# Second layer's queries and keys: high and low parts written by separate transfers; the experts' sum centred beside the root

## The chip, the cores and the metric

One Trainium2 chip, 8 NeuronCores, one launch. Each core computes 2 of the 16 sequences (256 tokens of 128 numbers each) and no core talks to another. The metric is the device time in microseconds of the slowest core. The engines are PE (TensorE), DVE (VectorE), ACT (ScalarE), POOL (GpSimd) and SP (SyncE, which here only issues DMAs).

## The reference

Two layers. Each takes the layer norm of its input (no gain) and adds an attention and a block with a mixture of experts. The changed code belongs to the second layer, L1: two attentions on the same normed input (`L1_attn`, and the one inside `L1_ffn`), then a mixture of eight experts.

```
x  = x + L0_attn(xn) + L0_ffn(xn)              # xn = layernorm(x)
xn = layernorm(x)
x  = x + L1_attn(xn) + L1_ffn(xn)

L1_attn: q, k, v = xn @ W.T + b;  softmax(q k^T * 8**-0.5) v;  @ Wo.T + bo     # 16 heads of 8
L1_ffn:  q, k, v = xn @ W;        the same attention;  @ Wo + bo
         out1 = (x + attn - mean) / sqrt(var + 1e-6) * ln1_g + ln1_b
         acc  = sum over the 2 best of 8 experts of gate * (gelu(out1 @ We1 + be1) @ We2 + be2)
         s    = out1 + acc
         return (s - mean(s)) / sqrt(var(s) + 1e-6) * ln2_g + ln2_b
```

## The kernel before

Tokens lie 128 to a tile, two tiles to a sequence. There are six attentions: 0 and 1 are L0's (one for each sequence), 2 and 4 are `L1_ffn`'s, 3 and 5 are `L1_attn`'s. There are four mixtures of experts: 0 and 1 of layer 0, 2 and 3 of layer 1. The order of the work on every engine is written out by hand in `ORDER` (L82): a word such as `most.16` is one step, and each engine runs its list in order, waiting on semaphores. A step that waits holds all that stands behind it on its engine.

**Queries and keys of the second layer.** For attentions 2 to 5, PE projects both into the PSUM bank `small` (`qk`, L999). ACT writes their rounded high part into `halves[:, :, 0, :]` (`high`, L605); DVE subtracts it from the projection and writes the rest, the low part, into `halves[:, :, 1, :]` (`low`, L1328). The tile `halves` is 128 partitions of four rows of 1 KB: query and key, high and low of each. SP then regroups them by head through DRAM. `put` (L473) waits for the low part and writes the whole of `halves`, 512 KB, to `by_head`. `copies` (L478) waits for that transfer and for POOL's `cleared`, and issues six DMAs of 128 KB each (L485): high, high, low into `ks` and high, low, high into `qs`. PE's `most` (L1007) takes raw scores from `ks` and `qs`; the first of an attention (`most.0`, `.8`, `.16`, `.24`) waits for all six copies, by a running count. DVE then takes row maxima (`take_most`, L1312), which come back as a fourth part of `qs` (`maxima`), and PE takes the shifted scores (`score`, L1021).

In SP's list the second sequence's part is `put.4 copies.4 put.5 copies.5`. In PE's list `most.16` stands behind `qk.5` and `fill.5` (ten matmuls on `eye` that compute nothing, L1102), and in front of `most.17 up.34 down.32`. DVE's list has `var_x1.2 norm_x1.2 low.4` there: the low part waits in line behind the norm of the mixture's input.

**The end of a mixture of the second layer.** When an expert's last product is added into `acc`, DVE runs `var_acc` (L1499: BATCH_NORM statistics, then `ve` = variance + 1e-6, L1216). POOL raises `ve` to the power -0.5 (`root`, L711, L715), which gives `rstd`. `norm_acc` (L1500) waits for it and runs four instructions: one for each tile that subtracts the mean and multiplies by `rstd` (L1223), one that multiplies by the gain (L1502), one that adds `res` (L1504). SP's `store` (L493) then writes the sequence out. At the very end DVE's list is `var_acc.3 add_o.5 norm_acc.3`; `add_o.5` adds the last attention's output to `res` (L1206).

Of the kernel before, what the change touches and what calls it, by code (L numbers as in the profile page):

```python
# [80 lines left out]

ORDER = {  # L82
    "sync": """
        put.2 copies.2 put.3 copies.3 maxima.2 maxima.3 put.4 copies.4 put.5 copies.5 maxima.4 maxima.5 store.0 store.1
    """,
    "tensor": """
        fill.10 turn_x.0 fill.2 q.0 v.0 k.0 turn_n1.0 k.1 q.1 spread.0 spread.1 fill.3 spread.2 fill.1 spread.3 fill.1
# [74 lines left out]
        take_most.23 split_most.4 take_most.24 take_most.25 add_b2.2 take_most.26 take_most.27 add.18 take_most.28  # L162
        take_most.29 add.19 take_most.30 take_most.31 split_most.5 add.20 add.21 divide.16 divide.17 divide.18 divide.19
        add_o.4 divide.20 var_x1.3 divide.21 norm_x1.3 take_logits.3 divide.22 router.3 add.22 compare.3 add.23 choose.3
        var_acc.2 norm_acc.2 add.24 add.25 add.26 add.27 add_b2.3 add.28 divide.23 add.29 add.30 add.31 var_acc.3
        add_o.5 norm_acc.3
    """,
    "gpsimd": """
        root.0 copy_wk.0 root.1 far.0 spread_copy.0 gain_n1.0 place.0 mask.0 mask.1 half_b1.0 root.2 mask.2 shift.0
# [38 lines left out]
def build(nc, a, out):  # L208
# [4 lines left out]
    with ctx:  # L213
# [6 lines left out]
        def signal(name, per=1):  # L220
            return Signal(semaphore(name), per)
# [136 lines left out]

        qk_proj, qk_high, qk_low, cleared, marked = (signal(n) for n in ("qk_proj", "qk_high", "qk_low", "cleared", "marked"))
        copies_landed, maxima_landed = signal("copies_landed", 16 * SPREAD_COPIES), signal("maxima_landed", 16)  # L360
        halves_out = signal("halves_out", 16)
        most_done, most_taken, most_split, most_turned, mostT_out = (
            signal(n) for n in ("most_done", "most_taken", "most_split", "most_turned", "mostT_out"))
        score_done = signal("score_done")
# [75 lines left out]
        def _(sp):  # L440
# [29 lines left out]
                    load_experts(sp, 1, which, half)  # L470
            y = out.rearrange("b (t p) d -> b p t d", p=P)

            def put(att):  # L473

                sp.wait_ge(qk_low.sem, qk_low.at(att - 2, 1))
                sp.dma_start(by_head[att - 2], halves[:, :, :, :].bitcast(f32)).then_inc(halves_out.sem, 16)

            def copies(att):  # L478

                sp.wait_ge(cleared.sem, cleared.at(att - 2, 1))  # L480
                sp.wait_ge(halves_out.sem, halves_out.at(att - 2, 16))
                for parts, which, kinds in ((ks, 1, (0, 0, 1)), (qs, 0, (0, 1, 0))):
                    for r, part in enumerate(kinds):
                        src = by_head[att - 2, :, which, part, :].rearrange("(m g) t -> m g t", g=G)
                        sp.dma_start(parts[r::PARTS, att % 2, :, :].bitcast(f32), src).then_inc(copies_landed.sem, 16)  # L485

            def maxima(att):

# [7 lines left out]
                sp.dma_start(y[b], X[:, b * T:(b + 1) * T, :]).then_inc(stored, 16)  # L496

            for what, i in work("sync"):
                if what == "put":
                    put(i)  # L500
                elif what == "copies":
                    copies(i)
                elif what == "maxima":
                    maxima(i)
                elif what == "store":
                    store(i)
# [3 lines left out]
        def _(act):  # L510
# [94 lines left out]
            def high(att):  # L605

                act.wait_ge(qk_proj.sem, qk_proj.at(att - 2, 1))
                if att > 2:

                    act.wait_ge(halves_out.sem, halves_out.at(att - 2, 0))  # L610
                if WEIGHTS_OF[att] == 2:
                    last = act.activation(halves[:, :, 0, :], small[:, :].rearrange("p (w l) -> p w l", w=2), ACT.Copy)
                else:
                    for which in range(2):
                        last = act.activation(halves[:, which, 0, :], small[:, which * L:(which + 1) * L], ACT.Identity,
                                              bias=bqk[:, which:which + 1])
                last.then_inc(qk_high.sem, 1)
# [567 lines left out]
        def _(v):  # L1185
            done = {dve: 0, rstd_ready: 0}

            def link(ins):

                done[dve] += 1  # L1190
                ins.then_inc(dve, 1)
                v.wait_ge(dve, done[dve])
# [135 lines left out]
            def low(att):  # L1328

                v.wait_ge(qk_high.sem, qk_high.at(att - 2, 1))  # L1330
                if WEIGHTS_OF[att] == 2:
                    last = v.tensor_tensor(halves[:, :, 1, :], small[:, :].rearrange("p (w l) -> p w l", w=2),
                                           halves[:, :, 0, :].bitcast(f32), ALU.subtract)
                else:
                    for which in range(2):
                        last = v.scalar_tensor_tensor(halves[:, which, 1, :], small[:, which * L:(which + 1) * L],
                                                      bqk[:, which:which + 1], halves[:, which, 0, :].bitcast(f32),
                                                      ALU.add, ALU.subtract)
                last.then_inc(qk_low.sem, 1)
                v.wait_ge(qk_low.sem, qk_low.at(att - 2, 1))  # L1340
                close()
# [84 lines left out]
            def batch(f):  # L1426
                return X[:, f % B * T:(f % B + 1) * T, :]

            def tiles(x_):
                return [x_[:, t, :] for t in range(T)]  # L1430

            FIRST_LOW = next(w for w in work("vector") if w[0] in ("q_low", "k_low"))
            for what, i in work("vector"):
# [63 lines left out]
                    add_product(o_proj, i, dst, dst)  # L1497
                elif what == "var_acc":
                    spread_of(tiles(acc[:, b]), 1e-6)  # L1499
                elif what == "norm_acc":  # L1500
                    link(norm(tiles(acc[:, b]), n1[:, b]))
                    link(v.tensor_tensor(n1[:, b], n1[:, b], row("L1_ffn_ln2_g"), ALU.mult))  # L1502

                    v.tensor_tensor(batch(i), res[:, b], n1[:, b], ALU.add).then_inc(out_ready.sem, 1)  # L1504
                elif what == "partial_max":
                    partial_max(i)
                elif what == "minus_max":
# [90 lines left out]
```

## Time and profile before

| what | us |
|---|---|
| time before, median of 3 (280.44 to 281.67) | 281.33 |
| the profiled execution's time | 282.46 |
| its span, slowest core (5) | 280.7 |
| spans of the eight cores | 276.3 to 280.7 |
| PE busy on core 5 | 257.7 (92% of the span) |
| DVE busy on core 5 | 189.9 (68%) |
| ACT busy on core 5 | 157.8 (56%) |
| POOL busy on core 5 | 62.2 (22%) |

All times inside the kernel are counted from the first instruction of the core. The execution's own time is 1.76 us more than the span of its slowest core. The order of reading is: the chain of work that ended last tells which waits lie on the path; the timeline around them tells which engine was idle and for whom; the same place on the other cores tells whether it is a matter of one core.

### The profile page before, as it was taken

To read this page: it belongs to the slowest core of one execution; us is meant where nothing else is said; L and a number is where in the kernel's file an instruction comes from. 1 tells how busy PE (TensorE), PEld (TensorE's weight loads), DVE (VectorE), ACT (ScalarE), POOL (GpSimd) and SP (SyncE) were. 2 spreads that over 40 slices of the span, in tenths; PEclk is the share of its full clock that TensorE was granted. 3 is DMA by queue.
4 is the path that set the end of the run, shared out by engine and by line. 5 is a ranking of instruction groups with operands and counts; after the bars stand their busy time and mean duration, and the time that the engine had idled before them with its cause. 6 is when DMAs were issued, how large, how long until landed. Compare 5 with 4: busy or idle time off the path is not lost.

```text
span 280.7 us, 6295 instructions; the slowest of 8 cores (276.3 to 280.7 us)
## 1 busy us (share of the span) xinstructions
PE 257.7 (92%) x2387; PEld 216.9 (77%) x2387; DVE 189.9 (68%) x474; ACT 157.8 (56%) x309; POOL 62.2 (22%) x70
## 2 busy tenths in 40 slices
PE   6478799999999989999999999989999999999991
PEld 4367678898978879868887876777788777989990
DVE  3388998997877668798999963458887114264224
ACT  2140258472742654768427687992335999992530
POOL 6276551341552332051000020400000003000000
PEclk9889799999999999999999999999999999999998
DMA  4889898000000000045100000131300000000000
GB/s 97 251 225 278 150 289 262 2 2 0 1 2 2 0 2 0 2 154 164 60 2 19 2 21 0 77 116 75 112 4 19 21 2 2 2 0 19 4 0 19
DMA packets 13516, 17.27 MB, mean 62 GB/s; under 512 B 2016, under 2 KB 8560, under 8 KB 13488
## 3 DMA queue, kind: packets, MB, share of 16 engines
q1 hardware_dynamic: 12688, 16.50, 20.5%
q10 hardware_dynamic: 800, 0.39, 0.5%
q8 instruction: 19, 0.31, 0.5%
q14 instruction: 9, 0.07, 0.1%
HBM read 14.00 MB, written 2.36 MB: 58 GB/s over the span
## 4 chain that ended last, share of the span: by engine, by line
PE 73%; DVE 10%; DMA 6%; ACT 4%; issue 3%; SPq 1%; POOL 1%; ACTq 1%; DVEq 0%; POOLq 0%
PE up_bank L1065 13%; PE down_bank L1084 10%; PE value_bank L1084 9%; PE score L1065 6%; PE score L916 5%; PE value_bank L983 4%; DMA wv<-in_L_attn_Wv 3%; PE small L848 3%; PE score L1017 3%; PE score L957 3%; PE value_bank L976 3%; PE score L1031 2%; PE score L903 2%; DVE pm L1276 2%; PE small L840 2%
## 5 line engine op out<-in xcount | busy, mean ns | idle before, releaser
L593 ACT ACTIVATE probs<-score 128x1024 f32<-128x1024 f32 x48 | 47.7, 1023 | 17.8 <-PE score L957 13.7
L1065 PE MATMUL up_bank<-hidT,w 128*128 128x256 f32 x176 | 46.9, 389 | 0.8 <-ACT half_up L568 0.4
L1316 DVE TENSOR_REDUCE most<-score 128x4 f32<-128x1024 f32 x32 | 38.1, 1221 | 5.3 <-PE score L1017 3.8
L715 POOL TENSOR_TENSOR rstd<-ve,half 128x2 f32<-128x2 f32 x12 | 8.6, 720 | 148.6 <-DVE ve L1216 148.5
L568 ACT ACTIVATE half_up<-up_bank,half_b 128x256 f32<-128x256 f32 x64 | 26.9, 474 | 24.4 <-PE up_bank L1065 22.1
L1065 PEld LDWEIGHTS up_bank<-hidT,w 128*128 128x128 f32 x176 | 30.2, 190 | 6.3 <-ACT half_up L568 1.8
L1084 PE MATMUL down_bank<-w,hT 128*128 128x128 f32 x256 | 32.9, 277 | 0.0
L1084 PE MATMUL value_bank<-w,hT 128*128 128x128 f32 x256 | 32.8, 277 | 0.0
L1084 PEld LDWEIGHTS down_bank<-w,hT 128*128 128x128 f32 x256 | 31.1, 192 | 1.5 <-issue 0.2
L1084 PEld LDWEIGHTS value_bank<-w,hT 128*128 128x128 f32 x256 | 30.9, 192 | 1.1
L1395 DVE SCALAR_TENSOR_TENSOR hT<-tanh_up,half_up 128x512 f32<-128x512 f32 x32 | 22.4, 705 | 3.7 <-ACT tanh_up L576 2.9
L1276 DVE TRANSPOSE_TENSOR_REDUCE pm<-score 128x16 f32<-128x512 f32 x32 | 22.1, 704 | 3.8 <-PE score L916 1.9
L751 POOL TENSOR_TENSOR shift<-nm,const 16x512 fp32r<-16x512 f32 x16 | 17.2, 1078 | 32.6 <-DVE nm L1289 32.3
L916 PE MATMUL score<-qx,toep 128*128 128x128 f32 x168 | 22.7, 275 | 0.0
L576 ACT ACTIVATE tanh_up<-half_up 128x512 f32<-128x512 f32 x32 | 20.2, 632 | 1.0
L916 PEld LDWEIGHTS score<-qx,toep 128*128 128x128 f32 x168 | 20.8, 191 | 0.0
L570 ACT ACTIVATE hT<-up_bank,b 128x256 f32<-128x256 f32 x24 | 10.0, 470 | 17.1 <-PE up_bank L1065 17.1
L1065 PE MATMUL score<-hidT,w 128*128 128x256 f32 x80 | 19.0, 381 | 0.0
L741 POOL TENSOR_TENSOR qm<-qs,const 128x1024 fp32r<-128x1024 f32 x8 | 16.0, 2003 | 9.6 <-PE score L916 9.2
L570 ACT ACTIVATE hT<-score,b 128x256 f32<-128x256 f32 x40 | 15.9, 485 | 3.9 <-PE score L1065 3.9
L983 PE MATMUL value_bank<-probs,vz 128*32 128x128 f32 x512 | 17.3, 276 | 0.2 <-DVEq L1419 0.2
L1065 PEld LDWEIGHTS score<-hidT,w 128*128 128x128 f32 x80 | 14.5, 191 | 1.8 <-issue 0.2
(174 smaller groups left out, 415.0 us busy)
## 6 DMA issues: line engine op xcount, KB each, us to landing
w<-in_L_ffn_w SPq DMA_DIRECT2D x2, 1024.0 KB, 11.5
w<-in_L_ffn_We SPq DMA_DIRECT2D x2, 1024.0 KB, 12.0
by_head<-halves SPq DMA_DIRECT2D x4, 512.0 KB, 2.9
ks<-by_head SPq DMA_DIRECT2D x12, 128.0 KB, 2.7
qs<-by_head SPq DMA_DIRECT2D x12, 128.0 KB, 2.7
qs<-mostT SPq DMA_DIRECT2D x4, 128.0 KB, 2.6
rows<-in_rows SPq DMA_DIRECT2D x1, 448.0 KB, 6.4
rows<-in_rows SPq DMA_DIRECT2D x1, 320.0 KB, 9.5
```

The lines of the kernel that those rows point to most:

```text
L568: last = act.activation(half_up[:, i % 2, ft % 2, :], src, ACT.Identity, scale=0.5, bias=half_b1[:, at])
L570: last = act.activation(hT[:, e % HIDDEN, ft, :], src, ACT.Gelu, bias=b1[:, 1, at])
L576: act.activation(tanh_up[:, i % 2, :, :], half_up[:, i % 2, :, :], ACT.Tanh).then_inc(tanh_done.sem, 1)
L593: act.activation(probs[:, x % KEPT, :], src[:, :], ACT.Exp, scale=SCALE).then_inc(probs_ready.sem, 1)
L751: pool.tensor_tensor(shift[0:16, k % 2, :, :], nm[:, k % 2, :].unsqueeze(1).broadcast_to((16, 16, 32)), const[0:16, EYE16:EYE16 + 16].unsq ...
L916: last = pe.matmul(view[:, :, m * RHO:(m + 1) * RHO], toep[:, at:at + P], qx[:, s // T % 2, :, l0:l0 + RHO], start=False, stop=True, skip_ ...
L983: last = pe.matmul(values_out[GD * n:GD * (n + 1), 0:P], vz[:, att % 2, kb, u, PAIR * (z % G) + e, :], p[:, at:at + P], start=u == kb == 0 ...
L1065: last = pe.matmul(hidden_bank(i)[:, (ft % 2) * L:(ft % 2 + 1) * L], w1[:, layer_of(f), e, ft * P:(ft + 1) * P], hidT[:, f % B, :], start= ...
L1084: last = pe.matmul(down_out[place][:, t * D:(t + 1) * D], hT[:, e % HIDDEN, ft, t * P:(t + 1) * P], w2[:, layer_of(f), e, ft, :], start=ft ...
L1276: last = v.tensor_reduce(pm[:, k % 2, kb * 16:(kb + 1) * 16], score_of(("scores", k))[:, kb * UH * U:(kb + 1) * UH * U].rearrange("p (b c) ...
L1316: v.tensor_reduce(most[:, att % 2, :, PAIR * jp:PAIR * jp + PAIR, g].rearrange("p t e -> p e t"), score_of(("most", m)).rearrange("p (e t ...
L1395: v.scalar_tensor_tensor(hT[:, e % HIDDEN, 2 * pair:2 * pair + 2, :], tanh_up[:, i % 2, :, :], 1.0, half_up[:, i % 2, :, :], ALU.add, ALU. ...
```

## The change

SP writes the two parts by two transfers. The high part is put (`put_high`) on ACT's signal, the low part (`put_low`) on DVE's, each with a semaphore of its own. `copies` becomes `copies_high` (four of the six DMAs) and `copies_low` (two). `copies_high` also waits, from attention 3 on, until all copies of the attention before have landed. ACT's `high` waits for the previous high transfer alone, and DVE's `low` gets a wait for the previous low transfer.

The end of a mixture gets a new DVE step, `centre_acc`, between `var_acc` and `norm_acc`: for each tile (sum - mean) * gain, which needs no `rstd`. `norm_acc` then does, for each tile, that times `rstd` plus `res`. In DVE's list the end becomes `var_acc.3 centre_acc.3 add_o.5 norm_acc.3`.

```diff
 "sync":
-  put.2 copies.2 put.3 copies.3 maxima.2 maxima.3 put.4 copies.4 put.5 copies.5 maxima.4 ...
+  put_high.2 put_low.2 copies_high.2 copies_low.2 put_high.3 put_low.3 copies_high.3 copies_low.3 maxima.2 maxima.3
+  put_high.4 put_low.4 copies_high.4 copies_low.4 put_high.5 put_low.5 copies_high.5 copies_low.5 maxima.4 ...
 "vector":
-  var_acc.2 norm_acc.2 add.24 ...  var_acc.3 add_o.5 norm_acc.3
+  var_acc.2 centre_acc.2 norm_acc.2 add.24 ...  var_acc.3 centre_acc.3 add_o.5 norm_acc.3

-            def put(att):
-                sp.wait_ge(qk_low.sem, qk_low.at(att - 2, 1))
-                sp.dma_start(by_head[att - 2], halves[:, :, :, :].bitcast(f32)).then_inc(halves_out.sem, 16)
+            def put(att, part, made, out_):
+                sp.wait_ge(made.sem, made.at(att - 2, 1))
+                sp.dma_start(by_head[att - 2, :, :, part, :], halves[:, :, part, :].bitcast(f32)).then_inc(out_.sem, 16)

-            def copies(att):
-                sp.wait_ge(cleared.sem, cleared.at(att - 2, 1))
-                sp.wait_ge(halves_out.sem, halves_out.at(att - 2, 16))
+            def copies(att, own, out_):
+                if own == 0:
+                    sp.wait_ge(cleared.sem, cleared.at(att - 2, 1))
+                    if att > 2:
+                        sp.wait_ge(copies_landed.sem, copies_landed.at(att - 2, 0))
+                sp.wait_ge(out_.sem, out_.at(att - 2, 16))
                 for parts, which, kinds in ((ks, 1, (0, 0, 1)), (qs, 0, (0, 1, 0))):
                     for r, part in enumerate(kinds):
-                        src = ...; sp.dma_start(...)
+                        if part == own:
+                            src = ...; sp.dma_start(...)

             def high(att):
-                    act.wait_ge(halves_out.sem, halves_out.at(att - 2, 0))
+                    act.wait_ge(highs_out.sem, highs_out.at(att - 2, 0))
             def low(att):
                 v.wait_ge(qk_high.sem, qk_high.at(att - 2, 1))
+                if att > 2:
+                    v.wait_ge(lows_out.sem, lows_out.at(att - 2, 0))

+                elif what == "centre_acc":
+                    g = rows[:, ROWS.index("L1_ffn_ln2_g"), :]
+                    for t in range(T):
+                        last = v.scalar_tensor_tensor(n1[:, b, t, :], acc[:, b, t, :], mv[:, t, 0:1], g, ALU.subtract, ALU.mult)
+                    link(last)
                 elif what == "norm_acc":
-                    link(norm(tiles(acc[:, b]), n1[:, b]))
-                    link(v.tensor_tensor(n1[:, b], n1[:, b], row("L1_ffn_ln2_g"), ALU.mult))
-                    v.tensor_tensor(batch(i), res[:, b], n1[:, b], ALU.add).then_inc(out_ready.sem, 1)
+                    done[rstd_ready] += 1
+                    v.wait_ge(rstd_ready, done[rstd_ready])
+                    for t in range(T):
+                        last = v.scalar_tensor_tensor(batch(i)[:, t, :], n1[:, b, t, :], rstd[:, t:t + 1], res[:, b, t, :],
+                                                      ALU.mult, ALU.add)
+                    last.then_inc(out_ready.sem, 1)
```

## Rows read from the trace of the kernel before

**Rows 1.** The page's chain that ended last, core 5: shares by engine.
```profile
PE 73%; DVE 10%; DMA 6%; ACT 4%; issue 3%; SPq 1%; POOL 1%; ACTq 1%; DVEq 0%; POOLq 0%
```

**Rows 2.** The chain in order of time, core 5: start us, us, what.
```profile
178.29 0.61 DVE halves L1332
...
178.92 2.93 DMA by_head<-halves
...
181.91 0.54 SPq L485
...
186.10 3.79 DMA qs<-by_head
```

**Rows 3.** Timeline, core 5: start, us, engine line op out<-in xcount [idle before <-releaser].
```profile
177.24 0.62 ACT L612 ACTIVATE halves<-small 128x512 fp32r<-128x512 f32 x1
...
187.17 1.33 PE L1102 MATMUL down_bank<-eye 128*128 128x128 f32 x10
...
187.79 0.82 ACT L570 ACTIVATE hT<-up_bank,b 128x256 f32<-128x256 f32 x2
...
190.02 0.51 PE L1017 MATMUL score<-ks,qs 32*128 32x256 f32 x8 [1.52 <-DMA qs<-by_head]
```

**Rows 4.** The same step `most.16` in the timelines of core 1 and core 6.
```profile
187.04 0.52 PE L1017 MATMUL score<-ks,qs 32*128 32x256 f32 x8 [0.58 <-DMA qs<-by_head]
187.89 0.51 PE L1017 MATMUL score<-ks,qs 32*128 32x256 f32 x8 [1.91 <-DMA qs<-by_head]
```

**Rows 5.** DMA issues, core 5: count, KB each, us to landing (whole run; 125 to 130).
```profile
out<-X SPq DMA_DIRECT2D x2, 128.0 KB, 1.9
...
by_head<-halves SPq DMA_DIRECT2D x1, 512.0 KB, 4.1
```

**Rows 6.** Busy time by stretch, core 5: PE, PEld, DVE, ACT, POOL, PEclk, DMA, GB/s.
```profile
189.00:190.00 1.00, 0.00 (x0) 0.01 (x1) 0.00 (x0) 0.34 (x1) 0.00 (x0) 1.00 0.03 3
190.00:217.00 27.00, 26.79 (x202) 21.93 (x203) 23.24 (x32) 9.73 (x24) 0.00 (x0) 1.00 0.17 54
```

**Rows 7.** Timeline, core 5, attentions 2 and 3: the transfer out, the next low part.
```profile
119.12 0.34 SPq L476 DMA_DIRECT2D by_head<-halves  x1
...
124.29 0.88 DVE L1336 SCALAR_TENSOR_TENSOR halves<-small,cols,halves 128x256 fp32r<-128x256 f32 x2
```

**Rows 8.** Timeline, core 5, the end of the kernel.
```profile
273.89 0.61 DVE L1416 SCALAR_TENSOR_TENSOR acc<-value_bank,gate,acc 128x128 f32<-128x128 f32 x2 [1.18 <-PE value_bank L1084]
...
275.49 0.17 DVE L1216 TENSOR_SCALAR ve<-mv 128x2 f32<-128x2 f32 x1
275.57 0.41 DVE L1206 TENSOR_TENSOR res<-res,small 128x256 f32<-128x256 f32 x1
275.80 0.69 POOL L715 TENSOR_TENSOR rstd<-ve,half 128x2 f32<-128x2 f32 x1 [22.92 <-DVE ve L1216]
276.53 0.60 DVE L1223 TENSOR_SCALAR n<-acc,mv,rstd 128x128 f32<-128x128 f32 x2 [0.55 <-POOL rstd L715]
277.16 0.43 DVE L1502 TENSOR_TENSOR n<-n,rows 128x256 f32<-128x256 f32 x1
277.62 0.42 DVE L1504 TENSOR_TENSOR X<-res,n 128x256 f32<-128x256 f32 x1
278.08 0.40 SPq L496 DMA_DIRECT2D out<-X  x1
```

**Rows 9.** Timeline, core 5: DVE and POOL side by side at 55 and at 125.
```profile
55.80 0.17 DVE L1216 TENSOR_SCALAR ve<-mv 128x2 f32<-128x2 f32 x1
55.87 1.29 DVE L1395 SCALAR_TENSOR_TENSOR hT<-tanh_up,half_up 128x512 f32<-128x512 f32 x2
56.11 1.01 POOL L715 TENSOR_TENSOR rstd<-ve,half 128x2 f32<-128x2 f32 x1 [3.06 <-DVE ve L1216]
...
125.52 2.13 DVE L1395 SCALAR_TENSOR_TENSOR hT<-tanh_up,half_up 128x512 f32<-128x512 f32 x2
125.74 1.36 POOL L751 TENSOR_TENSOR shift<-nm,const 16x512 fp32r<-16x512 f32 x1 [2.31 <-DVE nm L1289]
```

More of the change, by code:

```diff
@@ L83 @@
     "sync": """
-        put.2 copies.2 put.3 copies.3 maxima.2 maxima.3 put.4 copies.4 put.5 copies.5 maxima.4 maxima.5 store.0 store.1
+        put_high.2 put_low.2 copies_high.2 copies_low.2 put_high.3 put_low.3 copies_high.3 copies_low.3 maxima.2 maxima.3 put_high.4 put_low.4 copies_high.4 copies_low.4 put_high.5 put_low.5 copies_high.5 copies_low.5 maxima.4 maxima.5 store.0 store.1
     """,
@@ L164 @@
         add_o.4 divide.20 var_x1.3 divide.21 norm_x1.3 take_logits.3 divide.22 router.3 add.22 compare.3 add.23 choose.3
-        var_acc.2 norm_acc.2 add.24 add.25 add.26 add.27 add_b2.3 add.28 divide.23 add.29 add.30 add.31 var_acc.3
-        add_o.5 norm_acc.3
+        var_acc.2 centre_acc.2 norm_acc.2 add.24 add.25 add.26 add.27 add_b2.3 add.28 divide.23 add.29 add.30 add.31 var_acc.3
+        centre_acc.3 add_o.5 norm_acc.3
     """,
@@ L360, in build @@
         copies_landed, maxima_landed = signal("copies_landed", 16 * SPREAD_COPIES), signal("maxima_landed", 16)
-        halves_out = signal("halves_out", 16)
+        highs_out, lows_out = signal("highs_out", 16), signal("lows_out", 16)
         most_done, most_taken, most_split, most_turned, mostT_out = (
@@ L471, in _ @@
             y = out.rearrange("b (t p) d -> b p t d", p=P)
-            def put(att):
-                sp.wait_ge(qk_low.sem, qk_low.at(att - 2, 1))
-                sp.dma_start(by_head[att - 2], halves[:, :, :, :].bitcast(f32)).then_inc(halves_out.sem, 16)
-            def copies(att):
-                sp.wait_ge(cleared.sem, cleared.at(att - 2, 1))
-                sp.wait_ge(halves_out.sem, halves_out.at(att - 2, 16))
+            def put(att, part, made, out_):
[7 more added lines that the diff above has]
+                sp.wait_ge(out_.sem, out_.at(att - 2, 16))
                 for parts, which, kinds in ((ks, 1, (0, 0, 1)), (qs, 0, (0, 1, 0))):
                     for r, part in enumerate(kinds):
-                        src = by_head[att - 2, :, which, part, :].rearrange("(m g) t -> m g t", g=G)
-                        sp.dma_start(parts[r::PARTS, att % 2, :, :].bitcast(f32), src).then_inc(copies_landed.sem, 16)
+                        if part == own:
+                            src = by_head[att - 2, :, which, part, :].rearrange("(m g) t -> m g t", g=G)
+                            sp.dma_start(parts[r::PARTS, att % 2, :, :].bitcast(f32), src).then_inc(copies_landed.sem, 16)
             def maxima(att):
@@ L498, in _ @@
             for what, i in work("sync"):
[L499 to L502, printed above, removed]
+                if what == "put_high":
+                    put(i, 0, qk_high, highs_out)
+                elif what == "put_low":
+                    put(i, 1, qk_low, lows_out)
+                elif what == "copies_high":
+                    copies(i, 0, highs_out)
+                elif what == "copies_low":
+                    copies(i, 1, lows_out)
                 elif what == "maxima":
```

## The prediction, made before the changed kernel ran

> **What bounds the kernel now.** First the page's chain: 73% of the span is PE itself, 6% is DMA and 10% DVE [rows 1], so PE's own work is no place for this change and only waits that PE or the end stands in can pay. The chain in order of time shows where its DMA share of the second layer lies: one stretch, from 178.92 to 189.89, is a pure transfer chain. The low part of attention 4 ends, the transfer of `halves` out takes 2.93 us, six copies are issued one after the other from 181.91, and the last, issued at 186.10, lands 3.79 later [rows 2]. The timeline says what that costs: PE ends its fill at 187.17 + 1.33 = 188.50 and stands 1.52 us for the copies before `most.16` [rows 3]. On core 1 this stall is 0.58, on core 6 it is 1.91 [rows 4]; so it is real on other cores, but of unequal size. Behind it PE is busy 26.79 of 27 us [rows 6]: time won here isn't given back to an idle stretch soon. At the other end, the last thing before the final store is a serial tail: root, two instructions with `rstd`, gain, `res` [rows 8].
>
> **Part one, the separate transfers.** What the old chain waits for without need: ACT's high part of attention 4 ends at 177.24 + 0.62 = 177.86 [rows 3], but the transfer leaves at 178.92 [rows 2], since DVE runs the norm first and the low part after it. With its own signal the high part leaves about 0.04 later than it ends, at 177.90: 1.02 us earlier. SP has nothing else in its queue then (`maxima.3` is long past), and POOL's `clear.4` stands ahead of the root that the norm in front of `low.4` waits for, so it is past as well.
>
> How long 256 KB in rows of 1 KB take, no row shows. From below, the final store, 128 KB in pieces of 512 bytes, lands in 1.9. From above, the worst whole transfer took 4.1 [rows 5], and it had the end of six copies in front of it, which attention 4 does not have. The nearest row is the same transfer with all 512 KB, 2.93 [rows 2]; half the bytes should be a little faster, and I take 2.6 as an estimate between 1.9 and 2.93. So the high part has landed at 180.50, the first copy leaves at 180.56 instead of 181.91, 1.35 earlier.
>
> The low part goes out at 178.92, as the whole did, and by the same 2.6 lands at 181.5 (2.93: 181.85). The four high copies occupy SP from 180.56 for at least 4 times the 0.54 of the first one [rows 2], to about 182.9 with the gaps, so the low copies find their data there: that second wait costs nothing unless the low transfer takes over 4 us. All six copies are still issued back to back, so I keep their own length, 181.91 to 189.89 or 7.98 us [rows 2], and get the last landing at 188.54 and `most.16` at 188.67: the stall falls from 1.52 to about 0.17, a gain of 1.35 on core 5. If the landing takes 2.93, the gain is 1.02; if it takes 1.9, the whole 1.52. A core with a stall of 0.58 can win no more than 0.58. Core 5 was the slowest, but in another execution another core can be, so for the slowest core I take 1.2.
>
> What is late next: `up.34` needs the hidden values that ACT ends at 187.79 + 0.82 = 188.61 [rows 3], and it stands behind `most.16` and `most.17`, so about a microsecond after them; ACT does not hold it. DVE's row maxima wait for `most` itself. ACT's high part of attention 5 also comes early enough. All that follows is counted from PE, which is full to 217 [rows 6], so I let the gain pass to the end.
>
> Attentions 2, 3 and 5 have no stall at their first `most`, so earlier copies there are worth nothing. The added waits: DVE's `low.3` now waits for the low transfer of attention 2. That one leaves at 119.12 at the latest and `low.3` starts at 124.29 [rows 7]; it has 5.17 us and needs 2.6 to 4.1. If it were late, the experts' products behind it on DVE, which PE waits for, would be late by as much. `copies_high` waits for the copies of the attention before; for attention 4 these had to land before `most.8`, far earlier. One more issue for each transfer costs SP 0.3 to 0.6 us where it is idle.
>
> **Part two, the end.** Old: `ve` starts at 275.49, the root runs from 275.80 to 276.49, and then 0.60, 0.43 and 0.42 with small gaps bring the store to 278.08 [rows 8]. New: the instruction behind `ve` starts 0.07 after `ve` starts [rows 9], so `centre_acc.3` starts at 275.56. The nearest row for two instructions of this kind and size is the experts' sum, 0.61 for two of 128x128 [rows 8], with one input in PSUM; both inputs of the new one are in SBUF. It ends at 276.17. `add_o.5` (0.41), which was hidden beside the root, comes behind it with a gap of 0.03: 276.20 to 276.61. The root is ready at 276.49 and no longer what is waited for; the two last instructions take 276.64 to 277.25 (0.61), and the store is issued 0.04 later, at 277.29. That is 0.79 earlier.
>
> Against that stands contention of DVE and POOL. In the trace a root that runs beside two such instructions with both inputs in SBUF took 1.01 instead of 0.69, while the pair itself, four times as wide as here, took 1.29 against the 2.13 of the pair at 125.52 [rows 9]. With the root at 1.01 it ends at 276.81, and the store leaves at 277.50: a gain of 0.58. The new instructions are four times shorter, so the delay should be smaller; I take 0.7. The same step for the other sequence at 252 frees DVE half a microsecond earlier, and nobody waits for it: nothing.
>
> **Sum.** 1.2 + 0.7 = 1.9 us. The profiled execution took 282.46, 1.13 over the median of 281.33; it would become 280.6, and the median 279.4. The execution's 1.76 outside the span stays.
>
> **The rivals.**
>
> *The last copy does not come earlier.* The last microsecond before `most.16` moved only 3 GB/s with a DMA share of 0.03 [rows 6], and the last copy took 3.79 although it moves a fourth of what the 2.93 transfer moves [rows 2]: so some few pieces are late, and what delays them may not move with the issue. Then the stall stays, the gain is 0.7 for the end alone and the time 280.6; if half the stall goes, 280.0. For it speaks this trickle, against it that the copies are issued earlier and that little else moves.
>
> *POOL's root holds DVE.* At 125.52 two DVE instructions with both inputs in SBUF took 2.13 beside a POOL operation of 1.36 that started 0.22 after the first one, 0.8 more than the pair at 55.87 [rows 9]. If the root holds the second half of `centre_acc.3` in that way until its end at 276.49, that half ends 0.30 later at 276.79, `add_o.5` at 277.23, the last pair at 277.87 and the store leaves at 277.91: a gain of 0.17. With the root itself delayed until the first half's end at about 275.87, less than 0.1 is left. Then the gain is 1.2 to 1.4 and the time 280.1. Against it: at 55.87 it was a root, two elements wide, and the pair beside it was not slowed. The Trainium skill, SBUF — State Buffer, section "Who interferes with whom", states such a rule: a VectorE instruction with two SBUF inputs and a GpSimd instruction that reads SBUF share a port, and the second to issue blocks until the first has finished. By that rule the end would win 0.0 to 0.2, where the row of the root at 55 gives 0.58 to 0.79; the trace agrees with it at 125.52 and for the root at 56.11, not for the second DVE instruction there.
>
> *The transfer in 1 KB rows is slow (slower than before).* The place is attention 4's `put_high`. The copies, with such rows, take up to 3.79 for a fourth of the whole transfer's bytes. If the high part costs two of these, 7.58, it lands at 185.48 and `most.16` starts 3.63 later than before; less 0.7 at the end, 284.3. It decides at 4.65 us: at a landing of 3.95 the first copy leaves at 181.91 as before, and 0.7 more eats the gain at the end. Against it: the store moves pieces half as long and lands in 1.9 [rows 5].
>
> *The change doesn't do what it says.* If the high transfer left with the low one (SP held, or ACT's high part later than it was), only the shorter landing, 0.33, and the end would be won: 1.0, so 280.3.
>
> **How the numbers follow.** My forecast, both gains in the main: 0.58, gain 1.4 to 2.3, 279.0 to 279.9. The stall stays or half of it: 0.22, 280.0 to 280.6. POOL holds DVE: 0.07, 280.1. The two transfers leave together: 0.06, 280.3. Slow transfer: 0.07, 282 to 284. A measurement of this kernel can't tell less than 0.5%, 1.4 us, from no change. So faster by over 0.5% is the forecast but its lowest edge and the upper edge of two rivals, 0.59; the same 0.34; slower 0.07. The range: 278.6 (the whole stall and 0.79, and 0.4 of spread between runs) to 280.9 (the end alone, with 0.3 of spread).
>
> **What would show it.** Right: a transfer of the high part about 1 us before the low part at 178 to 179, the first copy 2.6 to 3.0 us after the end of ACT's high part instead of 4.05, a wait of PE for `qs` or `ks` before `most.16` below 0.3 on the slowest core, PE's work from there to 217 as long as before; at the end, from the start of `ve` to the issue of the store 1.8 to 2.0 us instead of 2.59, with `add_o.5` between the centring and the last pair. Wrong: a stall of a microsecond still there, a `centre_acc.3` of 0.9 us or more, a landing of the high part above 4 us, or a wait in front of `low.3`.

## The result, and the profile of the changed kernel

The changed kernel takes 279.5 us (median of 14 runs, 278.45 to 280.88); the kernel before, timed beside it, 281.24. The ratio, which is formed from the executions in the fast state (that of the two medians is 0.9938), is 0.9926 with a 95% interval of 0.9902 to 0.9951: 0.74% faster, which is small but clear of 1. For the time 279.4 was predicted. The profiled execution took 279.88; its slowest core is core 1, with a span of 278.1.

The page's chain of core 1, shares by engine, answers [rows 1]:

```profile
PE 78%; DVE 7%; ACT 4%; DMA 3%; issue 3%; POOL 2%; ACTq 1%; DVEq 0%; POOLq 0%
```

DMA went from 6% to 3%, DVE from 10% to 7%. The timeline of core 1 from the high part of attention 4 to its first scores answers [rows 2, 3]:

```profile
176.88 0.62 ACT L621 ACTIVATE halves<-small 128x512 fp32r<-128x512 f32 x1
...
177.52 1.59 SPq L476 DMA_DIRECT2D by_head<-halves  x2
177.85 0.69 DVE L1343 TENSOR_TENSOR halves<-small,halves 128x512 fp32r<-128x512 f32 x1
...
180.35 1.20 SPq L490 DMA_DIRECT2D ks<-by_head  x2
...
184.55 0.59 SPq L490 DMA_DIRECT2D qs<-by_head  x1
...
186.58 0.21 DVE L1314 RECIPROCAL rden<-down_bank 128x8 f32<-128x8 f32 x1 [0.47 <-PE down_bank L1004]
...
187.14 1.35 PE L1111 MATMUL down_bank<-eye 128*128 128x128 f32 x10 [0.17 <-issue]
...
188.43 0.51 PE L1026 MATMUL score<-ks,qs 32*128 32x256 f32 x8
```

The first transfer is issued 0.02 after the end of ACT's high part (176.88 + 0.62), not 1.06. The first copy follows 2.85 after that end (4.05 on core 5 before). `most.16` has no idle time in brackets: PE comes to it straight from the fill, and no other core shows a wait there either. The DMA view of the stretch 184.5 to 184.9 of core 1 gives the last copy 2.7 us to land, so it was there at 187.25, 1.2 before it was wanted. The page's DMA issues answer [rows 5]:

```profile
by_head<-halves SPq DMA_DIRECT2D x8, 256.0 KB, 2.7
ks<-by_head SPq DMA_DIRECT2D x12, 128.0 KB, 2.7
qs<-by_head SPq DMA_DIRECT2D x12, 128.0 KB, 2.9
```

The end of core 1 answers [rows 8]:

```profile
273.92 0.17 DVE L1225 TENSOR_SCALAR ve<-mv 128x2 f32<-128x2 f32 x1
274.00 0.61 DVE L1514 SCALAR_TENSOR_TENSOR n<-acc,mv,rows 128x128 f32<-128x128 f32 x2
274.23 0.69 POOL L724 TENSOR_TENSOR rstd<-ve,half 128x2 f32<-128x2 f32 x1 [22.91 <-DVE ve L1225]
274.64 0.42 DVE L1215 TENSOR_TENSOR res<-res,small 128x256 f32<-128x256 f32 x1
275.20 0.61 DVE L1520 SCALAR_TENSOR_TENSOR X<-n,rstd,res 128x128 f32<-128x128 f32 x2
275.85 0.38 SPq L501 DMA_DIRECT2D out<-X  x1
```

From `ve` to the store it is 1.93 instead of 2.59. The root, 0.69, lies wholly beside DVE's work.

**A measure that does not depend on the early part.** The start of the high part of attention 4 lies between 172.9 and 177.2 over the cores of the two traces, and the slowest core is mostly the one that starts latest there. So the experiments are read by the *stretch*: from the start of that ACT instruction to the issue of the last store. On core 5 of the kernel before it is 278.08 - 177.24 = 100.84 [rows 3, 8], on core 1 of the changed one 275.85 - 176.88 = 98.97. Read so from the timeline of each core:

| kernel | stretch, cores without a wait at `most.16` | cores with one | mean of 8 | `ve` to store |
|---|---|---|---|---|
| before | 99.26 (1 core) | 99.91 to 101.22 | 100.36 | 2.59 |
| changed | 98.93 to 98.97 (8) | none | 98.95 | 1.93 |
| `transfers_alone` | 99.59 to 99.61 (8) | none | 99.60 | 2.59 |
| `end_alone` | 98.58 to 98.59 (3) | 98.97 to 104.45 | 100.13 | 1.93 |
| `waits_alone` | 99.59 to 99.60 (4) | 100.12 to 104.62 | 100.54 | 2.59 |
| `both_late` | 99.20 (1) | 99.06 to 100.47 | 99.90 | 1.93 |
| `no_fill` | none | 98.36 to 98.39 (7), 101.21 | 98.73 | 1.93 |
| `short_fill` | 98.38 (8) | none | 98.38 | 1.93 |
| `pad14`, `pad18` | 98.85 to 98.87, 98.69 to 98.71 | none | 98.86, 98.70 | 1.93 |
| `one_table_no_fill` | none | 99.04 to 99.06 (8) | 99.05 | 1.93 |
| `centre_later` | 98.93 to 98.95 (8) | none | 98.94 | 1.93 |

The mean stretch fell by 1.41. (In `both_late` some cores wait at a second place too, see there.) But a core without any wait before, at 99.26, should have come to 99.26 - 0.66 = 98.60 and came to 98.95: 0.35 was lost on the way.

### The profile page after: what moved, and what is told of

The parts are those of the page before. It is cut to its first block, busy times and chain, and to the rows that moved or that the text cites. A ratio compares the mean times of both kernels' runs of the same rounds, so it can differ in the third digit from the quotient of the medians.

```text
span 278.1 us, 6304 instructions; the slowest of 8 cores (274.0 to 278.1 us)
## 1 busy us (share of the span) xinstructions
PE 258.3 (93%) x2387; PEld 217.3 (78%) x2387; DVE 189.5 (68%) x474; ACT 158.1 (57%) x309; POOL 62.2 (22%) x70
## 4 chain that ended last, share of the span: by engine, by line
PE 78%; DVE 7%; ACT 4%; DMA 3%; issue 3%; POOL 2%; ACTq 1%; DVEq 0%; POOLq 0%
PE up_bank L1074 14%; PE down_bank L1093 10%; PE value_bank L1093 10%; PE score L1074 6%; PE score L925 5%; PE value_bank L992 5%; PE small L857 3%; DMA wv<-in_L_attn_Wv 3%; PE score L1026 3%; PE score L1040 3%; PE value_bank L985 3%; PE score L966 3%; PE score L912 2%; PE small L849 2%; PE small L865 1%
## 5 line engine op out<-in xcount | busy, mean ns | idle before, releaser
L925 PE MATMUL score<-qx,toep 128*128 128x128 f32 x168 | 23.4, 280 | 0.0
L925 PEld LDWEIGHTS score<-qx,toep 128*128 128x128 f32 x168 | 21.5, 197 | 0.0
```

Source lines behind the costliest of these rows:

```text
L925: last = pe.matmul(view[:, :, m * RHO:(m + 1) * RHO], toep[:, at:at + P], qx[:, s // T % 2, :, l0:l0 + RHO], start=False, stop=True, skip_ ...
```

## The experiments

### Each half alone

`transfers_alone` is the changed kernel with the old end of the mixture; `end_alone` is the old kernel with the new end.

```diff
 transfers_alone
-  ... add.31 var_acc.3 centre_acc.3 add_o.5 norm_acc.3
+  ... add.31 var_acc.3 add_o.5 norm_acc.3          # norm_acc: four instructions, as before
 end_alone
-  ... add.31 var_acc.3 add_o.5 norm_acc.3          # SP: put, copies, as before
+  ... add.31 var_acc.3 centre_acc.3 add_o.5 norm_acc.3
```

> The separate transfers alone; the end of the kernel as before. My theory: the two parts add up. PE's wait before most.16 (0.58 to 1.91 us on the cores that had one) is gone on all cores, the tail from the start of ve to the issue of the last store stays 2.59 us, and the time falls by 1.2 to 1.5 us, ratio 0.995. Rival: the changed kernel's 2 us came from the end alone or from differences of the start; then this kernel is within 0.5 us of before, ratio over 0.998.

> The centring beside the root alone; the transfers as before. My theory: the tail from the start of ve to the issue of the store falls from 2.59 to 1.93 us, the wait before most.16 stays at 0.6 to 1.9 us, and the time falls by 0.66 us, ratio 0.9977. Rival: the port between DVE and POOL makes the tail longer in this surrounding, or the gain only shows with the transfers; then the ratio is 0.999 or above.

Measured: `transfers_alone` 281.33, ratio 0.9973 (0.994 to 1.0006); `end_alone` 282.79, ratio 0.9994 (0.9957 to 1.0031), beside 282.49 for the kernel before. Neither can be told from no change by its time. The traces can. `transfers_alone` has no wait at `most.16` on any core, and the old end. `end_alone` has the new end on all cores, and at `most.16` waits of 0.30 to 2.98 on five (0.6 to 1.9 were expected). So both halves do what they were to do. The ratio of `end_alone` lies on its rival's side, that of `transfers_alone` between theory and rival, and both intervals hold both; it is the traces that refute the rivals. Core 7 of `end_alone` also shows what a long wait costs. Its PE timeline and its busy time by stretch (PE, PEld, DVE, ACT, POOL, granted clock, DMA share, GB/s):

```profile
189.17 0.81 PE L1017 MATMUL score<-ks,qs 32*128 32x256 f32 x8 [2.98 <-DMA qs<-by_head]
189.91 2.08 PE L1065 MATMUL up_bank<-hidT,w 128*128 128x256 f32 x4
191.78 1.91 PE L1084 MATMUL down_bank<-w,hT 128*128 128x128 f32 x8
```

```profile
186.00:188.00 2.00, 0.19 (x2) 0.00 (x0) 0.01 (x1) 1.03 (x3) 0.00 (x0) 1.00 0.34 54
188.00:190.00 2.00, 0.83 (x9) 0.63 (x9) 0.00 (x0) 0.00 (x0) 0.00 (x0) 0.62 0.01 2
190.00:192.00 2.00, 2.00 (x6) 1.64 (x7) 1.92 (x3) 0.00 (x0) 0.00 (x0) 0.50 0.00 0
192.00:194.00 2.00, 2.00 (x10) 1.78 (x11) 1.31 (x2) 0.84 (x2) 0.00 (x0) 0.50 0.54 221
```

PE stood from 186.2 to 189.2; the granted clock fell to 0.50 of 2.4 GHz, that is to 1.2 GHz, and stayed there past 192. Four matmuls of `up` took 2.08 where cores without a wait show 1.13. The wait of 2.98 cost 104.45 - 98.58 = 5.87. Core 1 of the same run (wait 2.44, stretch longer by 4.05) and core 1 of `waits_alone` (1.99, longer by 5.0) show the same. What comes on top of the wait goes with how long the half clock lasted: 6.8 us on core 7 and on core 1 of `waits_alone` (2.9 and 3.0 on top), 3.4 on core 1 here (1.6 on top). By contrast, the 1.91 of core 6 in the kernel before [rows 4] cost about its own length, and the clock there stayed at 1.00. So the transfers that leave earlier also spare a core, in some executions, several microseconds of half clock. How often that happens in the timed runs no trace shows.

### Leaving early, or only being split

`both_late` lets the high part's transfer wait for the low part, as the old transfer did; all else is the changed kernel.

```diff
-  put(i, 0, qk_high, highs_out)
+  put(i, 0, qk_low, highs_out)
```

> The changed kernel, but the high part's transfer waits for the low part, so both leave together where the whole left before. My theory: what pays is leaving 1.04 us earlier. Then the first copy starts only 0.2 to 0.4 us earlier than before, a wait before most.16 is back on most cores, 0.3 to 1.2 us, and the time is about 1 us below before and 1 above the changed kernel (ratio 0.9965). Rival: two transfers of half the size, with the low copies last, are what shortens the chain; then the wait stays away, and the time is that of the changed kernel, ratio 0.9926.

Measured: 280.30, ratio 0.9933 (0.99 to 0.9965), not to be told from the changed kernel's by time, and nearer to the rival's 0.9926 than to the 0.9965 expected. By the trace it can: waits are back at `most.16` on seven cores, 0.05 to 1.12, and on six cores there is a new one of 0.16 to 1.05 at attention 5's first `most`. Core 7:

```profile
173.07 0.62 ACT L621 ACTIVATE halves<-small 128x512 fp32r<-128x512 f32 x1
...
174.76 1.20 SPq L476 DMA_DIRECT2D by_head<-halves  x2
177.34 1.19 SPq L490 DMA_DIRECT2D ks<-by_head  x2
...
185.78 0.52 PE L1026 MATMUL score<-ks,qs 32*128 32x256 f32 x8 [1.09 <-DMA qs<-by_head]
```

The transfer leaves 1.07 after the high part, the first copy 3.65 after it, and PE waits. Over the cores the first copy leaves 3.62 to 4.09 after the high part, in the kernel before 3.73 to 4.06: with both parts leaving together the pieces of half the size win nothing there. It is the earlier start that removes the wait at `most.16`. In the three other traces with the late transfer (before, `end_alone`, `waits_alone`) 16 of 24 cores wait there, in the five with the early one and the whole fill (changed, `transfers_alone`, `pad14`, `pad18`, `centre_later`) none of 40. The mean stretch is 99.90 - 98.95 = 0.95 longer than the changed kernel's, but that is no clean price of the early start, since the wait at attention 5 is in it. The kernel before has no wait there, although attention 5's transfer leaves 1.7 to 3.7 after its high part; so that wait comes with two late transfers, and which part of it is the second transfer's was not tried.

### The lost 0.35: a stop of VectorE

In the changed kernel DVE stands 0.47 before the reciprocal of `divide.15`, on all eight cores, although its input has been there for most of that time; core 4 of the kernel before, which has no wait at `most.16` either, shows no idle time in front of the same instruction:

```profile
183.82 0.21 DVE L1305 RECIPROCAL rden<-down_bank 128x8 f32<-128x8 f32 x1
```

`fill.5` needs the bank that this step reads, so it starts later, and `most.16` with it: 10.93 after the end of the high part, where that core had 10.58. The change adds waits to DVE's program in `low`. `waits_alone` is the old kernel with only such a wait added; it waits for a transfer that has long landed.

```diff
   v.wait_ge(qk_high.sem, qk_high.at(att - 2, 1))
+  if att > 2:
+      v.wait_ge(halves_out.sem, halves_out.at(att - 2, 0))
```

> The kernel before with one more wait in DVE's low parts of attentions 3 to 5, for a transfer that has long landed; nothing else. In the changed kernel and in every run with such waits DVE stands 0.47 us in front of the reciprocal of divide.15 although its input is there, and fill.5 behind it starts 0.36 later; without them 0.12. My theory: the waits move the later instructions in DVE's stream, and a short stop at a fixed place of the stream falls on divide.15. Then the stop of 0.47 is here too, on all cores, and most.16 starts no earlier than 10.9 us after the high part's end, where cores without a stall had 10.57 before. Rival: the stop comes with the new transfers or their earlier copies; then it is not here.

Measured: 283.54 in one execution (the kernel before beside it: 282.35). The stop is there on all eight cores; core 4:

```profile
183.01 0.21 DVE L1305 RECIPROCAL rden<-down_bank 128x8 f32<-128x8 f32 x1 [0.47 <-PE down_bank L995]
```

`most.16` starts at 10.93 on the four cores without a wait for copies, and their stretch is 99.60, exactly that of `transfers_alone`. So the added waits alone cost 99.60 - 99.26 = 0.34, and the rival, the new transfers, is out. If the stop sits at a place in the stream of instructions, more waits ahead must move it to an earlier instruction. `pad14` and `pad18` add 14 and 18 waits on a semaphore that has long been reached, at the start of the last layer's bias step:

```diff
   if i == B:
+      for _ in range(14):          # pad18: 18
+          v.wait_ge(more_rows_loaded, counts[more_rows_loaded])
```

> The changed kernel with 14 more waits on DVE at bias1.2 (around 115 us), each for a load that ended long before. My theory (a stop at a place of the stream): the stop leaves divide.15 for an instruction in front of it, and where DVE waits there anyway it costs nothing: from the high part's start to the last store's issue 98.6 us on all cores instead of 98.95. Rival: the stop belongs to divide.15 and its wait for PE; then it stays, at 98.95. The 14 waits themselves cost below 1 us of DVE at a place where ACT and PE could feel it; that would show ahead of the high part, not behind.

> The changed kernel, with eighteen more waits on an already reached semaphore in VectorE's program at the last layer's bias (fourteen moved the stop of 0.35 from the reciprocal of the last divide to the first comparison behind the two additions of v.5). Theory: the stop sits at a place in the stream of instructions, so four waits more put it ahead of the additions of v.5, where VectorE stands idle for 1.12 us for PE anyway: no stop at the comparison, none at the divide, distance 98.55 to 98.6 instead of 98.95 and most.16 10.57 behind the end of the high part instead of 10.93. Rival: the stop goes with an operation and not with the place, and stays at the comparison: distance 98.86 as with fourteen. Time 279.2, ratio 0.991.

Measured: `pad14` 280.96 in one execution (before: 282.35), `pad18` 279.56, ratio 0.9928 (0.9898 to 0.9958; before: 281.80). DVE's timeline of `pad14`, core 7:

```profile
182.17 0.49 DVE L1250 TENSOR_TENSOR vz<-small,rows 128x128 f32<-128x128 f32 x2 [1.12 <-PE value_bank L992]
183.16 0.23 DVE L1378 TENSOR_TENSOR cmp<-prob 128x64 f32<-128x64 f32 x1 [0.50 <-DVE vz L1250]
...
184.47 0.21 DVE L1314 RECIPROCAL rden<-down_bank 128x8 f32<-128x8 f32 x1
```

And of `pad18`, core 5:

```profile
184.04 0.68 DVE L1250 TENSOR_TENSOR vz<-small,rows 128x128 f32<-128x128 f32 x2 [1.13 <-PE value_bank L992]
184.87 0.23 DVE L1378 TENSOR_TENSOR cmp<-prob 128x64 f32<-128x64 f32 x1
...
186.19 0.21 DVE L1314 RECIPROCAL rden<-down_bank 128x8 f32<-128x8 f32 x1
```

With 14 waits more the stop is gone from the reciprocal and stands at the first comparison (0.50). With 18 it has moved on, between the two additions of `v.5`, whose pair takes 0.68 instead of 0.49, so that 0.19 of it is left. The stretch went to 98.86 and 98.70, where 98.6 and 98.55 to 98.6 were expected: the stop moved as the place theory says, but not as far as to an instruction where VectorE waits anyway.

The trace lets the place be counted. Of the VectorE instructions that it records, semaphore waits among them, the one behind the stop is the 444th in the changed kernel, in `waits_alone`, in `pad14` and in `pad18`, on all eight cores, although it is a reciprocal in the first two, a comparison in the third and an addition in the fourth. This settles the rival of `pad18`, that the stop goes with an operation. The 14 and 18 added waits are recorded as 7 and 9 instructions, so the four waits between the two runs moved the place by two instructions and not by four; the expectation had it ahead of both additions. In the kernel before, the 444th is the reduction `sel`, two instructions behind the reciprocal, and it starts 0.04 later behind its predecessor than in the changed kernel. The size goes with what stands between VectorE's last semaphore wait and the place: 0.35 with nothing between (changed kernel, `pad14`), 0.19 with one addition (`pad18`), 0.04 with two instructions (before). That work which is already released hides the stop, and a wait just ahead of it lays it open, fits these three figures; it was not tried by itself.

The profile also shows what travels with the stop. On the queue named `q14 instruction`, one packet runs 0.65 after the end of the stop: the DMA view of core 3 of the changed kernel, 185.40 to 185.50, where the reciprocal starts at 184.82:

```profile
q14 instruction: 1, 0.01, 31.4%
```

The earliest such packet of the eight cores, counted from the end of the high part, is at 10.00 in the kernel before (9.82 in `end_alone`, which has the same waits ahead of it), 9.72 in the changed one, 8.33 in `pad14` and 7.74 in `pad18`: it moves with the waits, and in the last three it comes 0.65 to 0.66 behind the start of the 444th instruction. The Trainium skill, Runtime: NRT & Kernel Launch, section "Instruction fetch mechanics", says that an engine's instruction memory is refilled in blocks by a DMA queue of its own, and that crossing from one block to the next is mostly hidden. The traces agree for the kernel before, where 0.04 is left of the stop; in the changed one, if the stop is such a crossing, it is not hidden and costs 0.35 on the path. That the packet is VectorE's own follows from its moving with VectorE's waits; that the refill is what holds the engine was not tried by itself.

### The fill that came onto the path

With the copies early, PE goes from `fill.5` to `most.16` without a gap, so the fill itself is on the path. `no_fill` takes it out, `short_fill` leaves two of its five.

```diff
-  ... values.15 fill.4 up.33 turn_values.15 qk.5 fill.5 most.16 ...
+  ... values.15 fill.4 up.33 turn_values.15 qk.5 most.16 ...             # no_fill
+  ... values.15 fill.4 up.33 turn_values.15 qk.5 fill.2 most.16 ...      # short_fill
```

> The changed kernel without fill.5, the ten matmuls that compute nothing between qk.5 and most.16. My theory: in the changed kernel the copies have landed 0.9 to 1.9 us before most.16, so the fill of 1.33 us now stands on the path where it had covered a wait. Without it most.16 starts 0.9 to 1.3 us earlier; up.34 behind it must still wait for ACT's hidden values, so only about 0.5 us of it reach the end: 0.5 us below the changed kernel, ratio to before 0.991. Rival: the place is bound by ACT's function tables anyway, and the fill costs nothing: no difference, or a loss if the granted clock falls below 1.00 between 176 and 217.

> The changed kernel, with two filling multiplications instead of five before the first scores of attention 4 (fill.5 becomes fill.2, 0.14 us each, so 0.4 less). Theory: since the copies now come early, the fill stands on the path, and what is behind it is ScalarE's gelu for up.34, 0.6 before the present place: the distance from the high part of attention 4 to the last store's issue should be 98.5 to 98.6 (98.95 in the changed kernel, 98.37 without any fill), and PE stands less before most.16 than without the fill, so that the granted clock stays at 1.00 in the stretch behind it on all eight cores. Rival: the copies end last on most cores and most.16 comes at the last landing, as without the fill: distance 98.4. Time 279.3, ratio 0.991 of the kernel before.

Measured: `no_fill` 279.66, ratio 0.9912 (0.9876 to 0.9947); `short_fill` 280.06, ratio 0.9922 (0.9886 to 0.9958). Neither can be told from the changed kernel by time. The stretch is 98.38 with the short fill on all cores, 0.57 less than in the changed kernel. The timeline of core 1 of `short_fill` shows what holds PE then:

```profile
187.85 0.68 PE L1111 MATMUL down_bank<-eye 128*128 128x128 f32 x4 [0.17 <-issue]
...
188.15 0.82 ACT L579 ACTIVATE hT<-up_bank,b 128x256 f32<-128x256 f32 x2
...
188.47 0.51 PE L1026 MATMUL score<-ks,qs 32*128 32x256 f32 x8
...
189.02 0.73 PEld L1074 LDWEIGHTS up_bank<-hidT,w 128*128 128x128 f32 x4 [0.24 <-ACT hT L579]
```

ACT's gelu ends at 188.97 and `up.34` starts with it. The fill takes 0.68 instead of 1.35, since two of its steps are four matmuls and not ten; the expectation had counted only 0.4 less, and 98.5 to 98.6 with it. ACT's gelu is the next bound; the rival's reason, the copies, is not it (0.03 of wait at `most.16` on one core, none on the others), though its number, 98.4, was the nearer one. Without any fill PE reaches `most.16` before the copies on all cores and waits 0.21 to 0.80 on seven, which costs nothing more, but on core 5 the copies came late:

```profile
186.76 0.51 PE L1026 MATMUL score<-ks,qs 32*128 32x256 f32 x8 [2.11 <-DMA qs<-by_head]
187.20 1.74 PE L1074 MATMUL up_bank<-hidT,w 128*128 128x256 f32 x4
```

Its clock was 0.50 from 188 to 190 and the stretch 101.21. In `short_fill` the granted clock is 1.00 from 186 to 196 on all eight cores. By its stretch it is the best kernel of the study; its time, and that of `no_fill`, lies within the interval of the changed one.

`one_table_no_fill` tried to remove that next bound: no fill, `qk.5` ahead of `up.33` on PE, and ACT's `top_exp.2` ahead of `hidden.32`, so that ACT loads one table of function values in this stretch instead of three.

```diff
-  ... up.33 turn_values.15 qk.5 fill.5 most.16 ...           # PE
+  ... qk.5 up.33 turn_values.15 most.16 ...
-  ... router_exp.2 hidden.32 take_values.15 top_exp.2 hidden.33 high.5 ...      # ACT
+  ... router_exp.2 top_exp.2 hidden.32 take_values.15 high.5 hidden.33 ...
```

> The changed kernel without fill.5, and ACT takes top_exp.2 ahead of hidden.32 instead of behind it, so that one function table is loaded in the stretch of the copies instead of three; qk.5 goes ahead of up.33 on PE. My theory: the last landing comes 6.2 to 6.8 us after the first copy where it took 6.4 to 7.5, hidden.33 ends about 0.7 us earlier, up.34 can start earlier, and the distance from the high part to the last store falls below the 98.37 of the kernel without the fill, to about 97.8. Rival: hidden.32 comes 1.2 us later behind top_exp.2, which waits for DVE, and up.33 with it: PE stands there, and the distance stays at 98.4 or grows.

Measured: 280.72, ratio 0.9921 (0.9877 to 0.9966), stretch 99.04 to 99.06, 0.1 worse than the changed kernel and 0.67 worse than `short_fill`. The timeline of core 0:

```profile
180.44 0.22 ACT L638 ACTIVATE eprob<-logit 128x16 f32<-128x16 f32 x1 [1.29 <-DVE logit L1370]
180.68 1.28 ACT L589 ACT_TABLE_LOAD   x1
182.08 0.82 ACT L579 ACTIVATE hT<-up_bank,b 128x256 f32<-128x256 f32 x2
...
182.31 1.03 PE L1012 MATMUL small<-xT,wqk 128*128 128x256 f32 x4
183.18 1.03 PE L1074 MATMUL up_bank<-hidT,w 128*128 128x256 f32 x4
...
184.78 0.21 DVE L1314 RECIPROCAL rden<-down_bank 128x8 f32<-128x8 f32 x1 [1.33 <-PE down_bank L1004]
...
185.29 1.13 PE L1074 MATMUL up_bank<-hidT,w 128*128 128x256 f32 x4
...
187.78 0.50 PE L1026 MATMUL score<-ks,qs 32*128 32x256 f32 x4 [0.48 <-DVE most L1325]
```

There is one table load, and the bound it was aimed at is gone: `up.34` starts 11.07 after the start of the high part (185.29 - 174.22), where it is 11.43 in `short_fill` (189.02 - 177.59). But `up.33` comes late, straight behind `qk.5` on PE and 0.28 after the end of the gelu in front of it, which had waited for DVE's logit. `turn_values.15` behind it is late with it, and so is DVE's `divide.15`, the reciprocal at 184.78. Everything behind that on DVE moves along, and PE waits 0.48 for DVE's row maxima before `most.18`, where the changed kernel and `short_fill` show no wait. So the loss is DVE's lateness and not, as the rival had it, PE standing at `up.33`; the rival's number, 98.4 or more, came true.

### Does the root hold VectorE?

`centre_later` puts `add_o.5` in front of `centre_acc.3`, so that the new pair, both inputs in SBUF, starts while the root runs.

```diff
-  ... centre_acc.3 add_o.5 norm_acc.3
+  ... add_o.5 centre_acc.3 norm_acc.3
```

> The changed kernel with add_o.5 in front of centre_acc.3, so that the centring starts while POOL's root already runs. If the root holds the port for as long as it runs (the rival of the prediction), the first half of the centring waits until the root ends, some 0.5 us, and the store is issued 2.2 to 2.4 us after ve. If the root holds it for a moment only (my reading of the row at 55.87), centre_acc.3 takes 0.61 as before, and the store is issued 1.9 to 2.0 us after ve starts, as in the changed kernel.

Measured: 278.65 in the profiled execution, and the end is 1.93 on all cores, as in the changed kernel. Core 0:

```profile
272.76 0.42 DVE L1215 TENSOR_TENSOR res<-res,small 128x256 f32<-128x256 f32 x1
273.00 0.69 POOL L724 TENSOR_TENSOR rstd<-ve,half 128x2 f32<-128x2 f32 x1 [22.91 <-DVE ve L1225]
273.33 0.62 DVE L1514 SCALAR_TENSOR_TENSOR n<-acc,mv,rows 128x128 f32<-128x128 f32 x2
273.98 0.62 DVE L1520 SCALAR_TENSOR_TENSOR X<-n,rstd,res 128x128 f32<-128x128 f32 x2
```

The pair starts at 273.33, with the root under way from 273.00 to 273.69, and takes 0.62, as where nothing runs beside it. A root of two elements a row does not hold it for the 0.69 that the profile shows. The Trainium skill, SBUF — State Buffer, section "Who interferes with whom", would have the second of the two wait until the first has ended; the pair should then have ended no earlier than 273.69 plus its own 0.6, or 274.3, and it ended at 273.95. The rows of 125.52 [rows 9], where a POOL operation over 512 elements did delay such a pair, still stand.

The gap of 0.15 behind `add_o.5` is here too, now in front of `centre_acc.3`, while the last pair follows the centring by 0.03. So it belongs to `add_o.5` and not to the wait for the root; in both orders the trace records a semaphore wait of the step's helper (L1209) in it.

## Why the prediction was right, and where it was not

*The high part leaves about 1.02 earlier.* Right: 0.02 to 0.03 after ACT's end on all cores, where 0.04 was taken.

*It lands in 2.6.* Right: 2.46 to 2.75 over the eight cores; the first copy leaves 2.57 to 2.86 after the high part's end, where 2.7 was worked out.

*The low copies find their data.* Right: on core 1 they are issued at 182.85, straight behind the four high ones.

*The copies keep their 7.98.* Too long. From the first issue to the last landing the changed kernel shows 6.4 to 7.5 and the kernel before 6.4 to 8.5; core 5, which the sum used, was near the upper end. So no residue of 0.17 was left of the wait, and 0.9 to 1.9 lie between the last landing and `most.16`.

*The added waits cost nothing.* Wrong: they moved a stop of DVE onto the path, 0.34 by `waits_alone`. This and the term before cancelled, by luck: `most.16` was foreseen 10.81 after the high part's end (188.67 - 177.86) and came at 10.93, now behind the fill and not behind copies. Without the stop it would have been 10.58, and core 5 would have won 1.6 instead of 1.24.

*1.2 for the slowest core.* Core 5 stood at 12.17 and the changed kernel stands at 10.93: 1.24.

*The gain passes to the end; attentions 2, 3 and 5 win nothing.* Right: `transfers_alone` has the same stretch on all eight cores to 0.02, and from the high part of attention 2 to that of attention 4 it is 59.52 to 59.57 in both kernels. But for attention 5 this holds only while the two parts leave early: in `both_late` its first scores wait on six cores.

*The end wins 0.7.* Measured 0.66 on every core, for another reason than the one that set the value, so that the size fits is luck. The contention that took it from 0.79 down did not come: root 0.69, centring 0.61. The gap behind `add_o.5`, taken as 0.03, is 0.14 to 0.15.

*The sum of 1.9.* Core 5's stretch of 100.84 became 98.94: 1.90. The mean over cores fell by 1.41, the median time by 1.74, and the interval of the ratio allows 1.4 to 2.8, so that the time alone could not have told the mean from the slowest core. The sum took one core's wait for that of whichever core is slowest; one trace of each kernel does not show that this gives the median. Of the rivals, *the last copy doesn't come earlier* falls with the landings at 9.0 to 10.05 after the high part's end, where they were at 10.2 to 12.4; *POOL's root holds DVE* with `centre_later`; the *slow transfer* with 2.46 to 2.75; and that both transfers leave together is what `both_late` made, not what the change did.

## What to carry to other kernels

A transfer made of two parts should leave part by part when the parts are ready a microsecond apart and it heads a chain of copies; but once the wait is gone, see what was put there to bridge it, as the filling matmuls here, for it is now the path. Measure a change of 0.7% by a stretch of the trace that begins behind the noise, on every core: a spread of 4 us in the start hid two halves that the traces show to 0.02. When waits are added to an engine's program, compare idle times in front of instructions that were not touched.

## What was not expected of the hardware

- A redundant wait, or a few, cost 0.34 to 0.36 us on the path here by moving a stop of VectorE along its program (0.47 idle in front of the reciprocal where 0.11 is usual); the stop is in front of the 444th recorded instruction on all eight cores of four kernels, whatever that instruction is.
- The issue of a copy on SP's queue mostly takes 0.6, but single ones take 1.66 (core 1 of the changed kernel, at 182.85) or 2.29 (core 5). The last landing does not follow it: it is 9.72 after the high part on core 1, but 9.99 and 10.04 on cores 3 and 7, where no issue took over 0.6.
- With waits of PE of 1.99 to 2.98 the granted clock was 0.50 for 3.4 or 6.8 us, and such a wait cost 1.3 to 2.5 times its length (2.83 for 2.11 in `no_fill`, with 3.4 us at 0.50; 5.02 for 1.99 in `waits_alone`, with 6.8).
